# Scores and p times v as one step per tile in an audio tower of one attention layer

## The diff under test

Scores of a tile become one step: the loops run over chunk, sequence and then all four rows of channel groups (32 partitions each), and both parts signal at once. p times v likewise. The result of a tile's scores lies in four banks: two of the step `s`, two set aside by an empty step `hold`, whose place in the list carries the waits for them. The sums of p get a bank of their own (`dn`). w_out is loaded as the sixth instead of the fourteenth transfer, and `crow` stands right behind the token products of the first tile. The small constants ride in the transfer of w_tok. The host lays out x of the chunks that VectorE sums so that the four frames of a token lie side by side; chunk 0 of tile 1 goes from VectorE to GpSimd. All four lists are written anew, with three groups of fill matmuls near the end of TensorE's list.

```diff
 ORDERS = {
     "pool": """
-        frames:11 frames:21 frames:31 keep:0 hb:0 hb:2 keep:01 hb:1 hb:3 keep:1 keep:11 keep:21 keep:2 keep:3
-        keep:31 h2b:0 h2b:1 h2b:2 h2b:3
+        frames:1 frames:11 frames:21 frames:31 hb:1 hb:0 hb:2 keep:0 keep:01 hb:3 keep:11 keep:1 keep:21 keep:2
+        keep:31 keep:3 h2b:0 h2b:1 h2b:2 h2b:3
     """,
     "act": """
-        pos:0 spread:0 bk:0 spread:3 spread:2 spread:1 lvar1:0 rstd1:0 hx:0 hnT:0 lvar1:1 rstd1:1 k:01 hx:1 q:01
-        k:0 hnT:1 q:0 v:0 lvar1:2 rstd1:2 q:11 hx:2 k:11 hnT:2 k:1 q:1 lvar1:3 k:2 rstd1:3 q:2 k:21 exp:0 q:21
-        exp:01 hnT:3 hx:3 v:1 k:3 exp:1 exp:11 v:3 pT:01 q:3 q:31 k:31 exp:21 pT:0 pT:1 exp:2 pT:11 pT:21 exp:3
-        ln:0 rden:0 pT:2 ln:1 rden:1 exp:31 v:2 pT:3 lvar2:0 rq:0 pT:31 lvar2:1 rq:1 ln:2 rden:2 ln:3 rden:3
+        pos:0 spread:0 spread:1 spread:3 spread:2 bk:0 lvar1:0 rstd1:0 hx:0 hnT:0 k:0 lvar1:1 q:0 rstd1:1 k:01
+        q:01 hx:1 v:0 hnT:1 lvar1:2 rstd1:2 q:1 hx:2 k:1 q:11 k:11 v:1 lvar1:3 hnT:2 rstd1:3 exp:0 exp:01 hx:3
+        k:2 q:2 hnT:3 k:21 q:21 exp:11 v:2 k:3 exp:1 q:3 k:31 q:31 pT:01 pT:11 exp:21 v:3 pT:0 exp:2 pT:1 ln:0
+        pT:21 rden:0 ln:1 exp:31 pT:2 rden:1 exp:3 ln:2 rden:2 lvar2:0 pT:31 rq:0 pT:3 lvar2:1 ln:3 rq:1 rden:3
         lvar2:2 rq:2 lvar2:3 rq:3
     """,
     "dve": """
-        frames:0 frames:01 st1:0 mv1:0 frames:1 hn:0 st1:1 mv1:1 frames:2 hn:1 frames:3 st1:2 mv1:2 max:01 hn:2
-        mask:01 max:0 st1:3 mask:0 mv1:3 z:01 ffn:0 z:0 hn:3 max:1 crow:0 mask:1 max:11 z:1 z:11 max:21 mask:11
-        mask:21 z:21 max:2 z:2 max:3 mask:2 mask:3 z:3 max:31 mask:31 z:31 oT:0 oT:1 h2:0 st2:0 h2:1 mv2:0 st2:1
-        mv2:1 qf:0 xi:0 qf:1 xi:1 xiT:0 oT:2 xiT:1 y:0 oT:3 h2:2 y:1 st2:2 h2:3 mv2:2 st2:3 mv2:3 qf:2 xi:2 qf:3
-        xi:3 xiT:2 xiT:3 y:2 y:3
+        frames:0 frames:01 st1:0 mv1:0 hn:0 frames:2 st1:1 mv1:1 frames:3 hn:1 st1:2 crow:0 mv1:2 ffn:0 max:01
+        hn:2 max:0 st1:3 mask:0 z:0 mv1:3 mask:01 z:01 hn:3 max:11 max:1 z:11 mask:1 z:1 mask:11 max:21 max:2
+        z:21 mask:21 mask:2 z:2 max:31 max:3 z:31 oT:0 mask:31 z:3 mask:3 h2:0 oT:1 st2:0 mv2:0 oT:2 h2:1 qf:0
+        st2:1 xi:0 mv2:1 h2:2 st2:2 xiT:0 qf:1 oT:3 mv2:2 y:0 xi:1 qf:2 h2:3 xiT:1 st2:3 xi:2 mv2:3 y:1 xiT:2
+        qf:3 xi:3 y:2 xiT:3 y:3
     """,
     "pe": """
-        warm:0@7 warm:1@6 warm:3@5 warm:2@4 pos:0@3 fill:4@0 tok:0@7 fill:2@0 tok:01@7 fill:4@0 tok:1@6 fill:1@0
-        hnT:0@3<pos:0 tok:11@6 fill:1@0 qk:01@7<warm:0 qk:0@3<hnT:0 tok:2@4 hnT:1@6<warm:1 v:0@7<qk:01 tok:21@4 s:01@0 tok:3@5 qk:11@7<v:0
-        s:0@2<qk:0 hnT:2@6<hnT:1 tok:31@5 qk:1@4<warm:2 qk:2@7<qk:11 qk:21@6<hnT:2 s:1@0<s:01 crow:0@4<qk:1
-        hnT:3@7<qk:2 s:11@2<s:0 v:1@6<qk:21 qk:3@7<hnT:3 s:21@4<crow:0,warm:3 v:3@6<v:1 pT:01@1<s:1 qk:31@0<s:1
-        s:2@2<s:11 pT:0@1<pT:01 pT:1@7<qk:3 s:3@4<s:21 pT:11@0<qk:31 pv:0@1<pT:0 pv:1@7<pT:1 pT:21@6<v:3 pv:01@1
-        s:31@2<s:2 dn:0@1 pv:11@7 pT:2@0<pT:11 dn:1@7 v:2@6<pT:21 pT:3@0<pT:2 proj:0@5<s:3 proj:1@7<pv:1
-        pv:2@6<v:2 pT:31@5<proj:0 pv:21@6 pv:3@7<proj:1 dn:2@6 pv:31@7 xiT:0@5<pT:31 dn:3@7 xiT:1@4<s:3
-        ff:0@5<xiT:0 proj:2@6<pv:2 ff:1@5<ff:0 proj:3@7<pv:3 xiT:2@7<proj:3 xiT:3@6<proj:2 ff:2@7<xiT:2
-        ff:3@6<xiT:3
+        warm:3@7 warm:2@6 warm:0@5 warm:1@4 pos:0@3 fill:4@0 tok:0@5 fill:4@0 tok:01@5 fill:1@0 crow:0@3<pos:0 fill:1@0 tok:1@4 fill:1@0 hnT:0@2 tok:11@4
+        qk:0@5<warm:0 tok:2@6 qk:01@2<hnT:0 tok:21@6 v:0@5<qk:0 hold:0@0 hnT:1@2<qk:01 s:0@3<crow:0,warm:1
+        tok:3@7 qk:1@2<hnT:1 tok:31@7 qk:11@5<v:0 v:1@6<warm:2 hnT:2@2<qk:1 hold:1@0<s:0 s:1@5<qk:11,v:1
+        qk:2@2<hnT:2 hnT:3@4<s:01 qk:21@3<s:01 v:2@7<warm:3 qk:3@2<qk:2 hold:2@3<qk:21,hnT:3 s:2@0<s:1
+        qk:31@7<v:2 pT:01@6<s:11 pT:11@2<qk:3 v:3@5<s:11 hold:3@6<pT:01,qk:31 pT:0@2<pT:11 s:3@0<s:21 pT:1@5<v:3
+        dn:0@4<s:2 pT:21@3<s:2 pv:0@2<pT:0 dn:1@5<pT:1 pT:2@4<dn:0 pv:1@3<pT:21 proj:0@2<pv:0 pv:2@5<dn:1
+        dn:2@4<pT:2 pT:31@7<s:3 proj:1@6<s:3 pT:3@4<dn:2 proj:2@5<pv:2 dn:3@7<pT:31 xiT:0@6<proj:1 pv:3@5<proj:2
+        ff:0@7<dn:3 proj:3@6<xiT:0 xiT:1@7<ff:0 fill:2@0 ff:1@7<xiT:1 xiT:2@6<proj:3 fill:2@0 ff:2@7<ff:1 xiT:3@6<xiT:2 fill:2@0 ff:3@7<ff:2
     """,
 }
 
 
 
-LOADS = "x00 pos wtok x01 cst x10 x11 wqk x20 x21 wv x30 x31 wo rows tern".split()
+LOADS = "x00 pos wtok x01 x10 wo x11 wqk x20 x21 wv x30 x31 rows tern".split()
 
 
 def turn(engine, name, t, i=0):
...
@@ -110,8 +109,7 @@
             return [sem(f"{name}{t}") for t in range(T)]
 
 
-        cst = sb("cst", [P, C_BIAS + 3 * CH + 1])
-        wtok = sb("wtok", [P, CH, D])
+        tokc = sb("tokc", [P, CH * D + C_BIAS + 3 * CH + 1])
         pos = sb("pos", [POS + 1, P + D])
         wqk = sb("wqk", [P, CH, 2 * D])
...
@@ -177,7 +177,7 @@
 
         def scores_in_psum(t, i):
 
-            first = banks["s", t, i]
+            first = banks["hold" if i == 0 else "s", t, 0]
             return ps[:, first:first + RPP, 0:CH * P]
 
         def keys_in_psum(t, i):
@@ -187,12 +187,11 @@
             return in_psum("warm", t)[:, 0:D]
 
         def den_in_psum(t):
-            return in_psum("pv", t)[:, D:2 * D]
+            return in_psum("dn", t)[:, 0:D]
 
         tok_w_in = sem("tok_w_in")
         pos_in = sem("pos_in")
         rows_in = sem("rows_in")
-        consts_in = sem("consts_in")
         qk_w_in = sem("qk_w_in")
         v_w_in = sem("v_w_in")
         out_w_in = sem("out_w_in")
...
@@ -436,7 +435,7 @@
             def frames(t, c):
 
                 dve.wait_ge(x_in[c][t], 16)
-                nc.vector.tensor_reduce(xsT[:, t, c, :], X[:, t, c, :].rearrange("p (f n) -> p n f", f=POOL), AX.X,
+                nc.vector.tensor_reduce(xsT[:, t, c, :], X[:, t, c, :].rearrange("p (n f) -> p n f", f=POOL), AX.X,
                                         ALU.add).then_inc(xs_done[c][t], 1)
 
             def attention_bias(t, i):
...
@@ -471,7 +470,7 @@
                                         ALU.subtract, ALU.mult).then_inc(hn_done, 1)
 
             def top_scores(t, i):
-                dve.wait_ge(s_ps, turn("pe", "s", t, i))
+                dve.wait_ge(s_ps, turn("pe", "s", t))
                 dve.nop(nofuse=True)
                 for r in range(RPP):
                     for g in range(HPP // RPP):
@@ -498,7 +497,7 @@
                 keep_top(dve, t, i)
 
             def normalise_p(t, i):
-                dve.wait_ge(pv_ps, turn("pe", "pv", t, 1))
+                dve.wait_ge(pv_ps, turn("pe", "pv", t))
                 dve.wait_ge(rden_done, turn("act", "rden", t))
                 nc.vector.tensor_tensor(oT[:, t, :, :], chunks_in_psum("pv", t),
@@ -584,6 +583,8 @@
                     pe.wait_ge(pT_done, turn("act", "pT", t, i))
                 elif name == "pv":
                     pe.wait_ge(oT_done, turn("dve", "oT", t))
+                elif name == "dn":
+                    pe.wait_ge(lden_done, turn("act", "ln", t))
                 elif name == "proj":
                     pe.wait_ge(h2_done, turn("dve", "h2", t))
                 elif name == "xiT":
@@ -605,7 +606,7 @@
 
             def project_v_bias(t, i):
 
-                pe.wait_ge(consts_in, 16)
+                pe.wait_ge(tok_w_in, 16)
                 pe.wait_ge(out_w_in, 16)
                 for c in range(CH):
                     last = nc.tensor.matmul(in_psum("crow", 0)[:, 0:D], v_bias[:, c:c + 1].broadcast_to([P, P]), wo[:, c, :],
@@ -641,17 +642,22 @@
                                 hnT[:, t, c, 64 * b:64 * b + 64], w, start=(c == 0), stop=(c == CH - 1))
                 last.then_inc(v_ps, 1)
 
+            def hold_banks(t, i):
+
+                pass
+
             def scores(t, i):
+
                 for c in range(CH):
                     pe.wait_ge(q_done, turn("act", "q", t, c))
                     pe.wait_ge(k_done, turn("act", "k", t, c))
                 for c in range(CH):
-                    for j in range(RPP):
-                        r = RPP * i + j
-                        at = slice(32 * r, 32 * r + 32)
-                        for b in range(2):
+                    for b in range(2):
+                        for r in range(ROWS):
+                            at = slice(32 * r, 32 * r + 32)
                             last = nc.tensor.matmul(
-                                scores_in_psum(t, i)[64 * b:64 * b + 64, j, c * P:(c + 1) * P], q[at, t, c, 64 * b:64 * b + 64],
+                                scores_in_psum(t, r // RPP)[64 * b:64 * b + 64, r % RPP, c * P:(c + 1) * P],
+                                q[at, t, c, 64 * b:64 * b + 64],
                                 k[at, t, c, b, :, :].rearrange("p a n -> p (a n)"), start=True, stop=True)
                 last.then_inc(s_ps, 1)
 
@@ -666,16 +672,17 @@
                 last.then_inc(pT_ps, 1)
 
             def weigh_v(t, i):
+
                 pe.wait_ge(v_done, turn("act", "v", t))
-                pe.wait_ge(pT_done, turn("act", "pT", t, i))
+                for half in range(PARTS):
```

(38 more changed lines are left out.)

## What the kernel has to compute

```python
def tok(x, W, b):                       # x: 64 x 250 x 256, f32
    sums = pad(x).reshape(B, 63, 4, 256).sum(axis=2)      # tokens of 4 frames
    out = sums / counts[None, :, None]                    # 4, and 2 for the last token
    return einsum('bmi,oi->bmo', concat([out, fourier(position)]), W) + b

def attn(x):                            # 16 heads of 16 channels, 63 tokens
    q, k, v = split(x @ w_qkv + b_qkv)
    scores = einsum('bhnd,bhmd->bhnm', q, k) * 16 ** -0.5
    _, idx = top_k(scores, 6)           # int(0.1 * 63)
    scores = scores * mask - 1e9 * (1 - mask)
    return (softmax(scores) @ v) @ w_out + b_out

def ffn(x):                             # 8-bit activations, ternary weights
    x_int = clip(round(x / scale), -127, 127)
    return (x_int * scale) @ (ternary_weight - 1).T + bias

h = tok(x)
h = h + attn(layernorm(h))
out = h + ffn(layernorm(h))
```

## The kernel as it stood

| | |
|---|---|
| time, median of 2 runs | 59.84 us (59.44 to 60.24) |
| time of the profiled execution | 59.02 us |
| its span on the slowest core | 56.6 us |
| TensorE matmuls, busy | 48.0 us (85%) |
| VectorE, busy | 39.8 us (70%) |
| ScalarE, busy | 32.9 us (58%) |
| GpSimd, busy | 21.6 us (38%) |
| TensorE on the chain that ended last | 70% of the span |
| VectorE on that chain | 9% |
| granted TensorE clock, mean of the core | 0.971 |

### One profiled run, no edit

One profiled execution on the slowest core, in us unless ns is written; L12 is line 12 of the kernel. 1 busy time (PEld: TensorE's weight loads), 2 busy tenths in 40 slices (PEclk: granted clock), 3 DMA queues, 4 the chain that ended last, 5 costly groups with the idle time before them and its releaser, 6 DMA issues.

```text
span 56.6 us, 1536 instructions; the slowest of 8 cores (55.6 to 56.6 us)
## 1 busy us (share of the span) xinstructions
PE 48.0 (85%) x534; PEld 33.2 (59%) x534; DVE 39.8 (70%) x140; ACT 32.9 (58%) x90; POOL 21.6 (38%) x30
## 2 busy tenths in 40 slices
PE   4999676499999999999999999999999999704800
PEld 1343134077776889977888778865877956402200
DVE  2033043937933999999999899979639789889630
ACT  4400438333995394999689999478963863061000
POOL 5920002507070000007999995655179100550000
PEclk9999999999999999999999999999999999999555
DMA  0687999979950000000000000000000000220022
GB/s 0 178 87 212 259 350 350 305 182 301 368 226 12 0 0 0 0 6 6 12 0 0 0 0 0 0 12 0 0 0 0 12 0 0 93 93 0 0 93 93
DMA packets 2786, 4.59 MB, mean 81 GB/s; under 512 B 443, under 2 KB 988, under 8 KB 2780
## 3 DMA queue, kind: packets, MB, share of 16 engines
q1 hardware_dynamic: 2780, 4.51, 27.2%
HBM read 3.99 MB, written 0.52 MB: 80 GB/s over the span
## 4 chain that ended last, share of the span: by engine, by line
PE 70%; DMA 10%; DVE 9%; issue 3%; SPq 2%; ACT 1%; DVEq 0%; ACTq 0%
PE ps L628 13%; DMA X<-in_x 10%; PE ps L653 8%; PE ps L664 8%; PE ps L639 7%; PE ps L603 7%; PE ps L675 7%; PE ps L696 7%; PE ps L687 4%; DVE xsT L439 3%; PE ps L703 2%; PE ps L619 2%; PE ps L611 2%; PE ps L710 2%; SPq L285 1%
## 5 line engine op out<-in xcount | busy, mean ns | idle before, releaser
L268 POOL TENSOR_TENSOR pr<-e,pr 128x504 f32<-128x504 f32 x8 | 10.1, 1263 | 12.6 <-ACT e L407 11.6
L478 DVE MAX8 top<-ps 128x8 f32<-128x63 f32 x64 | 9.1, 215 | 0.5 <-PE ps L653 0.5
L439 DVE TENSOR_REDUCE xsT<-X 128x128 f32<-128x512 f32 x5 | 5.1, 1016 | 5.5 <-DMA X<-in_x 5.5
L628 PE MATMUL ps<-hnT,wqk 128*128 128x128 f32 x64 | 8.1, 278 | 0.0
L628 PEld LDWEIGHTS ps<-hnT,wqk 128*128 128x128 f32 x64 | 7.7, 192 | 0.7 <-issue 0.6
L603 PE MATMUL ps<-wtok,xsT 128*128 128x256 f32 x16 | 5.2, 407 | 2.3 <-DVE xsT L439 1.6
L391 ACT ACTIVATE k<-ps,bk_par,cst 128x128 f32<-128x128 f32 x16 | 6.5, 463 | 1.0 <-PE ps L628 1.0
L308 POOL TENSOR_TENSOR X<-X 128x256 f32<-128x256 f32 x3 | 2.2, 725 | 9.8 <-DMA X<-in_x 9.8
L653 PE MATMUL ps<-k,q 32*64 32x128 f32 x128 | 5.3, 280 | 0.0
L486 DVE TENSOR_TENSOR e<-ps,top 128x504 f32<-128x504 f32 x8 | 5.3, 671 | 0.0
L493 DVE TENSOR_TENSOR pr<-ps,top 128x504 f32<-128x504 f32 x8 | 5.2, 670 | 0.1
(11 more groups left out here) (65 smaller groups left out, 79.8 us busy)
## 6 DMA issues: line engine op xcount, KB each, us to landing
X<-in_x SPq DMA_DIRECT2D x8, 256.0 KB, 6.6
wqk<-in_w_qk SPq DMA_DIRECT2D x1, 512.0 KB, 6.7
out<-y SPq DMA_DIRECT2D x4, 128.0 KB, 1.7
wtok<-in_w_tok SPq DMA_DIRECT2D x1, 256.0 KB, 5.3
wv<-in_w_v SPq DMA_DIRECT2D x1, 256.0 KB, 8.1
wo<-in_w_out SPq DMA_DIRECT2D x1, 256.0 KB, 8.5
bias_rows<-in_rows SPq DMA_DIRECT2D x1, 256.0 KB, 8.7
tern_i<-in_w_ffn SPq DMA_DIRECT2D x1, 256.0 KB, 8.8
```

Of the source, the lines that this page charges most:

```text
L268: eng.tensor_tensor(keys(pr, t, i), keys(e, t, i), keys(pr, t, i), ALU.mult).then_inc(p_done[i][t], 1)
L439: nc.vector.tensor_reduce(xsT[:, t, c, :], X[:, t, c, :].rearrange("p (f n) -> p n f", f=POOL), AX.X, ALU.add).then_inc(xs_done[c][t], 1)
L478: last = nc.vector.max(out=top8[:, t, i, r * (HPP // RPP) + g, :], in_=keys_in_psum(t, i)[:, r, g, :])
L628: last = nc.tensor.matmul(chunks_in_psum("qk", t, c)[:, o, :], wqk[:, ci, at:at + P], hnT[:, t, ci, :], start=(ci == 0), stop=(ci == CH - 1))
```

## Measured

Change in run time: -4.5%.

The changed kernel took 56.89 us (median of 11 runs, 56.59 to 57.84) beside 59.53 us of the kernel before (10 runs): 2.64 us less. The ratio is 0.955, 95% interval 0.950 to 0.960. Some executions of every kernel here are slower by more than 1.5%, most of them with a lower granted clock on some cores; the ratios leave them out, the medians and ranges do not.

What follows compares the result with a forecast made beforehand. The prediction took VectorE and TensorE as both nearly full, VectorE the fuller from the first scores on. An earlier start (1.2 us) plus fewer VectorE waits (1.2 us) made 2.4 us off 59.84, thus 57.4 us, range 55.6 to 59.3.

Steps and rivals of the forecast that it cites:

- faster: Whole kernel: faster by over 2%, chance 0.74; within 2% 0.2; slower 0.06.
- The first tile's full scores were to reach VectorE 1.2 us earlier: Start of the kernel: tile 0's full scores reach VectorE about 1.2 us earlier, although the second half goes with the first.
- The pieces: Start: frame sum read in place, 0.35 us off; third VectorE sum to GpSimd, about 0.5 us; bias product, 1.06 us, moved.
- The changes were to free 3.4 us of TensorE: TensorE's full stretch: merged scores and p times v gain 2.4 us in all, with the bias product 3.4 us of work.
- 0.2 us a tile for scores and 0.4 for p times v: Middle, TensorE: gains expected from merging halves of 0.60 us (scores) and 0.57 us (p times v); merged, 0.6 to 1.2 each.
- Most of the freed work was to be slack, and about 1.2 us of VectorE's waits were to go: Middle: VectorE keeps all 64 maxima, so freed TensorE work mostly becomes slack; about 1.2 of VectorE's 3 us of waits go.
- The tail was to stay as it is: End of the kernel: the last two tiles' tail stays unchanged.
- The way to slower, held banks: Four score banks held: VectorE waits 0.7 us at three tiles; early w_out delays the start 0.7 us: 60.2 us; slower 0.06.

## Looking back

### Why the prediction held, and which of its steps did not

The forecast was 57.4 us (55.6 to 59.3) and "faster"; it took 56.89. The number came out by luck, from steps that missed in opposite directions. It was to come from an earlier start of VectorE's maxima (1.2 us) and a shorter stretch behind them (1.2 us). In the profiled executions the start came 1.37 us later, the stretch from the first maxima to the last result was 2.98 us shorter (32.92 against 35.90), and 0.66 us went outside the slowest core's span, which the forecast did not have.

**The main cause.** Cheaper score and p times v steps on TensorE are what made the kernel faster: both halves of a tile in one step, for p times v with the matmuls ordered across all four rows. Two score steps of 16 matmuls took 0.60 us each; merged, 32 take 0.62 us. p times v went from 0.95 us a tile (two steps, 3.8 us for all eight) to 0.58. With fill matmuls ahead of the scores, at about the scores' old price, the kernel took 58.84 us instead of 56.89 (1.95 us); with the old order inside p times v, and inside the scores, 57.89 (1.0 us, all of it behind the last maxima). The place of the bias product is worth 0.6 us on TensorE (57.51 us with its price put into the full stretch, by the medians). All three put back gave 60.54 us: 3.65 us, about the sum of the single ones (3.57). As the kernel before took 59.53, the rest of the change costs 1.0 us on balance.

**The first tile's full scores were to reach VectorE 1.2 us earlier: failed.** The maxima began 1.37 us later (19.97 us against 18.60). The pieces were there: a frame sum of 0.69 us instead of 1.02, the first normalisation at 10.17 us instead of 11.39, and TensorE through with the whole tile's scores at 18.6 us, where it was through with the first half at 18.4 and with the second at 20.5. A part of the start was lost on the way: TensorE stood 1.71 us for w_out, as the bias product was now in front. What decided is that the new VectorE list puts the feed-forward constants ahead of the first maxima; they wait for the last transfer of all and end at 19.97. I had read the list for the frame sums and not for them. With the bias product left out and w_out late again, tile 0's scores were ready 1.1 us earlier and the span was 54.9 us instead of 55.0; with strided frame sums the time was 56.81 us. Nothing that TensorE or the frame sums gained ahead of that wait reached the end.

The late start is not a loss of 1.37 us. The constants (0.85 us in the middle of the kernel before) and the bias addition (0.41) are done by then. With the constants put between the first maxima, these started 1.29 us earlier, but the next at 21.52 us instead of 21.46, and the kernel took 58.07 us. With the constants behind the first tile's scores they took 3.4 us beside GpSimd, and the kernel 60.60 us or more.

**The changes were to free 3.4 us of TensorE: too small, by the scores.** I took 0.2 us a tile for scores and 0.4 for p times v. The differences are 0.58 for scores (1.20 less 0.62) and 0.37 for p times v (0.95 less 0.58): the first was mis-sized, the second was right. With the bias product's 1.06 it makes 4.9 us in all. I thought of matmuls in different rows, which ran side by side in part already. For scores nearly all of the gain is the merging: in the old order, but merged, 32 score matmuls took 0.65 us; with one full-array matmul between the halves, 0.59 us each again. That a short step pays largely for its entry and exit fits this, and is not shown apart from the halves' overlap. The Trainium skill, "TensorEngine Tiling (Array Packing)", Key Properties, says that a change of tiling mode drains the engine; that fits these numbers too, which do not separate the drain from the halves' lost overlap. For p times v the order of the rows counts more: 0.83 us merged in the old order, 0.58 with four rows side by side.

**Most of the freed work was to be slack, and about 1.2 us of VectorE's waits were to go: the net came out, the reason failed.** VectorE's idle time behind its first maxima fell by 1.10 us (3.95 to 2.85). But freed TensorE work was mostly not slack. Of 2.56 us of fill put ahead of the scores, 1.95 showed; of some 1.1 us of slower matmuls, 1.0; of 1.07 in the full stretch, 0.62. Three quarters pass through. With all three put back VectorE's idle time was 6.29 us: they are worth 3.4 us of it, and the rest of the change took 2.3 back. VectorE was full on average, but it waited for TensorE at the start of each tile's maxima and again behind the last ones, and work put in front of such a wait is paid almost whole: with fill ahead of the scores its three waits grew from 0, 0.58 and 0.21 us to 0.32, 1.27 and 0.90.

**The tail was to stay as it is: held.** From the last projection read to the last result it is 5.04 us before and 5.26 after, though the granted clock no longer falls there (mean 0.95 from 42 us on before, 1.00 after). The fill matmuls that the change adds near the end were not tried apart.

**The way to slower, held banks: it exists, but at another engine.** I named waits of VectorE. The wait is TensorE's: 1.19 us before tile 1's scores until VectorE has read tile 0's. Another 0.49 us before tile 1's v is for a read by ScalarE. Between 20 and 36 us TensorE was busy in all 16 us before and in 13.6 after. These waits and the later start of the maxima are the likely seat of the 1.0 us that the rest of the change costs; it is argued from the trace and was not isolated. That VectorE must now wait for a whole tile is not it: with the scores handed over by halves the cores at full clock had spans of 58.0 to 58.3 us, against 57.9 to 58.6 with the same three prices and whole tiles.

The 0.66 us outside the span are narrowed down and not explained: they came back (2.17 to 2.53 us outside, against 1.68 to 1.78) when the bias product was left out and w_out was loaded fourteenth again, and in no other kernel made from the changed one.

### What to carry to other kernels

Price a short TensorE step by what stands around it, not by its matmuls alone: here, merging two small tiled steps gave the second half of the scores for 0.02 us. Add up all steps of a kind, too: one of 0.57 us was not the mean of the eight of p times v. Before calling freed work slack, look at which wait of the full engine it stands in front of; here a VectorE with 3 us of waits in 36 still passed three quarters of TensorE's work to the end. When an order list is rewritten, read it for every step that waits on a late transfer, not only for the steps that the change is about. And compare the time outside the span as well: 0.66 of the 2.64 us lay there.

### What the runs showed of the hardware

- Small VectorE instructions with two operands in SBUF can last as long as GpSimd's. Over one column they took 0.15 us in the kernel before, and 1.16 and 1.18 us, with the feed-forward constants behind the first tile's scores, beside two products of GpSimd's that took 2.60 us together, the second ending with them (27.70 and 27.69 us). The Trainium skill, "SBUF — State Buffer", "SBUF: two separate sides", states an exclusive lock of a port pair between the two, held for the whole instruction; by that rule the trace agrees. In the changed kernel it costs 0.5 us at 19.05 (0.62 us for such an instruction, beside GpSimd's residual additions). The conversion of the ternary weights ahead of it took 0.91 us beside the same additions, and 0.42 alone.
- The same kernel can lose its clock on some cores only. With the feed-forward constants between the first maxima, TensorE idled 1.45 and 0.28 us near 24 us; three cores were then granted 0.57 to 0.60 of full between 25 and 29 us and five 1.00. The changed kernel, with waits of 0.49 and 1.19 us there, kept 1.00 on all eight from 24.5 to 36 us in the profiled execution.
- A reduction over four elements that lie side by side took 0.69 us, over four at a stride of 512 bytes 1.02 us, for the same 512 elements a partition.
